# First layer 1 with two steps side by side, the shift's parts summed amid the scaling, and turns of shift add and low piece on VectorE

## The chip, the cores and the metric

One Trainium2 chip, all 8 cores, each with its own share of the tokens and no exchange between them. The time is device microseconds of the slowest core. Each core has TensorE (PE), VectorE (DVE), ScalarE (ACT), GpSimd (POOL) and SyncE (SP), which issues most of the DMAs. All times below are us unless marked ns.

## The reference

The input x is 32 x 512 tokens of 512 features, with a condition row t per sequence and a mask m over tokens. Cut to what matters here:

```python
emb = silu(t) @ ada_w + ada_b                            # shift, scale, gate_msa
norm = where(m, layernorm(x) * (1 + scale) + shift, 0)
ssm_out = where(m, mlp(norm, ssm) + mlp(norm, bwd), 0)   # two small MLPs with exact gelu
x = x + gate_msa * ssm_out
ff_ada = silu(t) @ ffada_w + ffada_b                     # shift_mlp, scale_mlp, gate_mlp
ff_norm = layernorm(x) * (1 + scale_mlp) + shift_mlp
h = gelu_tanh(ff_norm @ ff_w1 + ff_b1)                   # 512 -> 1024
return x + gate_mlp * (h @ ff_w2 + ff_b2)                # 1024 -> 512
```

Only some tokens are masked in; the MLP of the last three lines (pipe `b` in the kernel) runs over all of them.

## The kernel before

Each core has 2048 tokens in 4 tiles of 512 (J = 4 columns of 128 tokens). Products run in fp32 split into a high and a low piece: each product of two matrices is three matmuls, high by high, high by low and low by high (L960 to L962 in layer 1, L968 to L970 in layer 2). ScalarE makes the high pieces (`cut`, L429), VectorE the low pieces of data (`low_input` L590, `low_hidden` L597), GpSimd the low pieces of weights (`w1_lo` L367, `w2_lo` L371).

There is no planner: every engine has its own program in a fixed order, written by hand, and semaphores tie the programs together. The part that matters here is the first tile, pipe `b` with s = 0. Its order of work:

1. The scale and the shift come from the condition. `strips` (L898) multiplies the condition by a third of the weights and increments `parts_done`. `add_parts` (L668) on VectorE adds the bias rows, writes `whole` and increments `parts_ready`. `spread_parts` (L904) on PE sums and spreads the result to all tokens into PSUM. This runs once for the scale (bank `ps_x[0]`) and once for the shift (the first 128 columns into `ps_h[1]`, then all 512 into `ps_x[1]`); each of the three spreads increments `first_done`.
2. VectorE multiplies the four columns of the centred tile `xhat` by 1 + scale (L678, semaphore `b.scaled`), then sums the shift's parts (L668), then adds the shift to the four chunks of 128 features (L687, `b.xhat_ready`), then makes the four low pieces `y_lo` (L590, `b.y_lo_ready`).
3. PE turns the chunks: for each of the K = 4 chunks it waits for that chunk's `xhat_ready`, issues four transposes into bank `ps_o[k]` (L923), increments `x_turned` and issues one idle matmul (L871). This whole loop stands ahead of layer 1 in PE's program.
4. ScalarE copies each turned chunk as the high piece `y_hi` (L429). VectorE's low piece of a chunk waits for that.
5. Layer 1 (`layer1`) has M = 8 steps, one per 128 hidden features; each step sums K = 4 chunks of three matmuls into bank `ps_h[m % 2]`. From m = 2 on a step waits for ScalarE's high hidden piece of the step two before. The first step waits for `y_lo` chunk by chunk, and in tile 0 each step waits for its low weights (`w1_lo_ready`). After m = 1, `find_slots` issues three small matmuls (L989) whose result VectorE turns into token numbers (`find_4`, L640 to L643, `tok_ready`).
6. ScalarE takes each finished step in `cut_hidden`: two activations (L450, L451), then in tile 0 two cuts of weights. VectorE makes the low hidden piece (L597).
7. Behind layer 1 PE does the strips and spreads of four more thirds of weights (`later_strips`, `later_table`), then layer 2, which sums into `ps_o[0]` to `ps_o[3]`. The thirds come from SP (`load_third`, L259): the second is issued when the chunks are turned, the third when half of the low weights of layer 1 are done, the fourth when all of them are. The next x tile is issued when the first of these strips is done.

## Time and profile before

| what | us |
|---|---|
| median of 3 runs (249.36 to 251.21) | 249.56 |
| profiled execution | 249.37 |
| its span (slowest of 8 cores; all 246.4 to 247.5) | 247.5 |
| PE busy (1192 matmuls) | 235.8 (95%) |
| DVE busy (243 instructions) | 134.3 (54%) |
| ACT busy (148 instructions) | 86.3 (35%) |
| POOL busy (64 instructions) | 65.3 (26%) |

The profile is of one execution, on the slowest core. Starts are counted from the span's start. Matmuls are pipelined and their ends are modelled: a row of 0.39 is not the spacing of two products. A bracket behind a row says how long its engine sat idle before it and what ended that.

### The profile page before, as it was taken

To read this page: it belongs to the slowest core of one execution; us is meant where nothing else is said; L and a number is where in the kernel's file an instruction comes from. 1 tells how busy PE (TensorE), PEld (TensorE's weight loads), DVE (VectorE), ACT (ScalarE), POOL (GpSimd) and SP (SyncE) were. 2 spreads that over 40 slices of the span, in tenths; PEclk is the share of its full clock that TensorE was granted. 3 is DMA by queue.
4 is the path that set the end of the run, shared out by engine and by line. 5 is a ranking of instruction groups with operands and counts; after the bars stand their busy time and mean duration, and the time that the engine had idled before them with its cause. 6 is when DMAs were issued, how large, how long until landed. Compare 5 with 4: busy or idle time off the path is not lost.

```text
span 247.5 us, 3064 instructions; the slowest of 8 cores (246.4 to 247.5 us)
## 1 busy us (share of the span) xinstructions
PE 235.8 (95%) x1192; PEld 193.1 (78%) x1192; DVE 134.3 (54%) x243; ACT 86.3 (35%) x148; POOL 65.3 (26%) x64
## 2 busy tenths in 40 slices
PE   4968999999999999999999999999999999999991
PEld 4726788538888888887799999888888888888891
DVE  6778244649979822692538332527994282235231
ACT  3204878440010455601058852345201125440000
POOL 5204789802200220063038782060030000000000
PEclk9999999999999999999999999999999999999999
DMA  6999999299820675000410450220000004001111
GB/s 108 296 321 334 258 330 321 70 279 247 250 112 0 254 183 168 3 0 0 110 61 3 169 172 0 95 59 30 0 0 0 3 0 171 0 4 44 42 45 48
DMA packets 11924, 28.39 MB, mean 115 GB/s; under 512 B 1109, under 2 KB 2405, under 8 KB 10880
## 3 DMA queue, kind: packets, MB, share of 16 engines
q1 hardware_dynamic: 11216, 26.81, 34.7%
q0 software_dynamic: 512, 1.13, 2.1%
q8 instruction: 11, 0.18, 0.3%
q10 hardware_dynamic: 176, 0.21, 0.2%
q14 instruction: 9, 0.07, 0.1%
HBM read 22.82 MB, written 5.83 MB: 116 GB/s over the span
## 4 chain that ended last, share of the span: by engine, by line
PE 90%; DMA 4%; DVE 2%; SPq 1%; ACT 1%; issue 0%; DVEq 0%
PE ps_h L960 12%; PE ps_o L968 12%; PE ps_h L962 12%; PE ps_h L961 12%; PE ps_o L970 11%; PE ps_o L969 11%; DMA early<-in_L_cond_ffada_w 4%; PE ps_x L934 2%; PE ps_h L1031 2%; PE ps_o L1047 2%; PE ps_h L1032 2%; PE ps_h L1033 2%; PE ps_o L1046 2%; PE ps_o L1045 2%; PE ps_x L904 2%; DVE xhat L678 1%
## 5 line engine op out<-in xcount | busy, mean ns | idle before, releaser
L597 DVE TENSOR_TENSOR h_lo<-whole,h_hi 128x512 fp32r<-128x512 f32 (+1 forms) x40 | 29.2, 731 | 58.7 <-ACT h_hi L451 58.5
L968 PE MATMUL ps_o<-w_hi,h_hi 128*128 128x512 f32 (+1 forms) x128 | 50.6, 395 | 0.0
L960 PE MATMUL ps_h<-y_hi,w_hi 128*128 128x512 f32 x128 | 50.1, 392 | 0.0
L962 PE MATMUL ps_h<-y_hi,w_lo 128*128 128x512 f32 x128 | 49.8, 389 | 0.0
L961 PE MATMUL ps_h<-y_lo,w_hi 128*128 128x512 f32 x128 | 49.8, 389 | 0.0
L970 PE MATMUL ps_o<-w_hi,h_lo 128*128 128x512 f32 (+1 forms) x128 | 49.1, 384 | 0.0
L969 PE MATMUL ps_o<-w_lo,h_hi 128*128 128x512 f32 (+1 forms) x128 | 49.0, 383 | 0.0
L450 ACT ACTIVATE whole<-ps_h,b_all 128x512 f32<-128x512 f32 (+1 forms) x40 | 26.1, 653 | 56.6 <-PE ps_h L962 48.6
L962 PEld LDWEIGHTS ps_h<-y_hi,w_lo 128*128 128x128 f32 x128 | 24.0, 188 | 5.0
L960 PEld LDWEIGHTS ps_h<-y_hi,w_hi 128*128 128x128 f32 x128 | 24.0, 188 | 5.0
L961 PEld LDWEIGHTS ps_h<-y_lo,w_hi 128*128 128x128 f32 x128 | 24.0, 188 | 4.9
L970 PEld LDWEIGHTS ps_o<-w_hi,h_lo 128*128 128x128 f32 x128 | 24.1, 188 | 4.8
L968 PEld LDWEIGHTS ps_o<-w_hi,h_hi 128*128 128x128 f32 x128 | 24.1, 188 | 4.7 <-issue 0.2
L969 PEld LDWEIGHTS ps_o<-w_lo,h_hi 128*128 128x128 f32 x128 | 24.1, 188 | 4.6 <-issue 0.2
L429 ACT ACTIVATE y_hi<-ps_x 128x512 fp32r<-128x512 f32 (+1 forms) x16 | 8.8, 549 | 50.7 <-PE ps_x L934 37.7
L451 ACT ACTIVATE h_hi<-ps_h,b_all 128x512 fp32r<-128x512 f32 (+1 forms) x40 | 25.8, 644 | 0.0
L393 POOL TENSOR_TENSOR ring_lo<-raw,ring_hi 128x512 fp32r<-128x512 f32 x16 | 21.1, 1327 | 17.7 <-ACT ring_hi L429 17.7
L590 DVE TENSOR_TENSOR y_lo<-ps_x,y_hi 128x512 fp32r<-128x512 f32 (+1 forms) x16 | 10.1, 632 | 24.4 <-ACT y_hi L429 24.4
L361 POOL TENSOR_TENSOR rstd<-var_eps,minus_half 128x3 f32<-128x3 f32 (+1 forms) x10 | 8.3, 862 | 56.4 <-DVE var_eps L557 56.4
L701 DVE TENSOR_TENSOR ps_o<-ps_o,table_b 128x512 f32<-128x512 f32 (+1 forms) x16 | 10.3, 677 | 12.2 <-PE ps_o L970 12.2
L367 POOL TENSOR_TENSOR w_lo<-raw,w_hi 128x512 fp32r<-128x512 f32 x8 | 10.4, 1319 | 11.3 <-ACT w_hi L429 11.2
L429 ACT ACTIVATE w_hi<-raw 128x512 fp32r<-128x512 f32 x16 | 9.2, 628 | 9.8 <-DMA raw<-in_L_cond_ff_w 9.8
(143 smaller groups left out, 310.6 us busy)
## 6 DMA issues: line engine op xcount, KB each, us to landing
raw<-in_L_cond_ff_w SPq DMA_DIRECT2D x3, 1024.0 KB, 14.7
x_sb<-in_x SPq DMA_DIRECT2D x3, 1024.0 KB, 7.1
out<-x_sb SPq DMA_DIRECT2D x3, 1024.0 KB, 4.2
early<-in_L_cond_ffada_w SPq DMA_DIRECT2D x4, 512.0 KB, 11.3
raw<-in_L_cond_ada_w SPq DMA_DIRECT2D x2, 1024.0 KB, 12.5
raw<-in_L_cond_ssm_w SPq DMA_DIRECT2D x2, 1024.0 KB, 16.7
raw<-in_L_cond_bwd_w SPq DMA_DIRECT2D x2, 1024.0 KB, 12.4
x_sb<-in_x SPq DMA_DIRECT2D x2, 512.0 KB, 7.0
```

What stands on the lines that cost most here:

```text
L367: nc.gpsimd.tensor_tensor(w1_cut(w1_lo, m), raw_w1(m), w1_cut(w1_hi, m).bitcast(F32), ALU.subtract).then_inc(w1_lo_ready, 1)
L393: nc.gpsimd.tensor_tensor(to, ring_raw(i), cut.bitcast(F32), ALU.subtract).then_inc(ring_lo_ready, 1)
L429: return nc.scalar.activation(to, of, ACT.Copy)
L450: nc.scalar.activation(whole[:, m % 2, 0:width], summed, func, bias=b1[:, m:m + 1])
L451: nc.scalar.activation(h_hi[:, m, 0:width], summed, func, bias=b1[:, m:m + 1]).then_inc(pipe.h_hi_ready, 1)
L597: nc.vector.tensor_tensor(h_lo[:, m, 0:width], whole[:, m % 2, 0:width], h_hi[:, m, 0:width].bitcast(F32), ALU.subtract).then_inc(pipe.h_l ...
L960: nc.tensor.matmul(to, cut_hi, hi, start=(k == 0), stop=False)
L961: nc.tensor.matmul(to, cut_hi, lo, start=False, stop=False)
L962: last = nc.tensor.matmul(to, cut_lo, hi, start=False, stop=(k == K - 1))
L968: nc.tensor.matmul(to, hi, w2_hi[:, m, part], start=(m == 0), stop=False)
L969: nc.tensor.matmul(to, hi, w2_lo[:, m, part], start=False, stop=False)
L970: return nc.tensor.matmul(to, lo, w2_hi[:, m, part], start=False, stop=(m == M - 1))
```

## The change

VectorE's program for tile 0 is reordered: the sum of the shift's parts goes between the second and the third scaling, and after the scalings come shift adds 0 and 1, then low piece 0, shift add 2, low piece 1, shift add 3, low pieces 2 and 3. PE's first layer 1 gets a function of its own, `first_layer1`: its first two steps run chunk by chunk side by side, and its steps rotate over three banks (`ps_h[0]`, `ps_h[1]`, `ps_o[3]`). The slot matmuls, and VectorE's `find_4`, come after m = 2 and not after m = 1. `cut_hidden` takes the list of banks. At the end `first_layer1` waits for the high hidden piece of m = 5, the last in `ps_o[3]`. The loop of PE that turns the chunks is not touched, and no instruction that does work is added or removed.

```diff
--- before.py
+++ after.py
@@ -173,6 +173,9 @@
 
         block = ctx.enter_context(nc.Block())
 
+
+        first_banks = [ps_h[0], ps_h[1], ps_o[J - 1]]
+
         last_halves = [(ps_o[J - 1][:, 0:D // 2], slice(0, D // 2)), (ps_x[0][:, 0:D // 2], slice(D // 2, D))]
 
         def wait_alone(eng, semaphore, value):
@@ -440,13 +443,13 @@
                     act.wait_ge(pipe.x_turned, K * t + k + 1)
                     cut(y_hi[:, k, 0:width], of[banks[k]][:, 0:width]).then_inc(pipe.y_hi_ready, 1)
 
-            def cut_hidden(pipe, s, b1, func, width=W, between=lambda m: None):
+            def cut_hidden(pipe, s, b1, func, width=W, between=lambda m: None, banks=ps_h):
                 for m in range(M):
                     act.wait_ge(pipe.h_summed, M * s + m + 1)
                     if m >= 2:
 
                         act.wait_ge(pipe.h_lo_ready, M * s + m - 1)
-                    summed = ps_h[m % 2][:, 0:width]
+                    summed = banks[m % len(banks)][:, 0:width]
                     nc.scalar.activation(whole[:, m % 2, 0:width], summed, func, bias=b1[:, m:m + 1])
                     nc.scalar.activation(h_hi[:, m, 0:width], summed, func, bias=b1[:, m:m + 1]
                                          ).then_inc(pipe.h_hi_ready, 1)
@@ -476,7 +479,7 @@
                     elif i < HALF + M:
                         cut_w2(i - HALF)
 
-            cut_hidden(b, 0, b1_b, ACT.Gelu_apprx_tanh, W, cut_weights)
+            cut_hidden(b, 0, b1_b, ACT.Gelu_apprx_tanh, W, cut_weights, first_banks)
             for i in range(4):
                 act.wait_ge(mods_done, i + 1)
                 if tables[i] is scale_a:
@@ -674,22 +677,30 @@
             nc.vector.tensor_copy(b1_all[:, :], ps_h[1][:, 0:2 * M]).then_inc(b1_ready, 1)
             dve.wait_ge(first_done, 1)
             for j in range(J):
+                if j == J // 2:
+                    dve.wait_ge(parts_done, 2)
+                    add_parts(1, ps_x[1], shift_b)
                 dve.wait_ge(centred, j + 1)
                 nc.vector.scalar_tensor_tensor(out=xhat[:, j, :], in0=ps_x[0][:, :], scalar=1.0, in1=xhat[:, j, :],
                                                op0=ALU.add, op1=ALU.mult).then_inc(b.scaled, 1)
-            dve.wait_ge(parts_done, 2)
-            add_parts(1, ps_x[1], shift_b)
-            dve.wait_ge(b.scaled, J)
-            for k in range(K):
+
+            def add_shift(k):
                 dve.wait_ge(first_done, 2 if k == 0 else 3)
                 part = xhat[:, :, P * k:P * k + P]
                 shift = (ps_h[1][:, 0:P] if k == 0 else ps_x[1][:, P * k:P * k + P])
                 nc.vector.tensor_tensor(part, part, shift.rearrange("p (o n) -> p o n", o=1).to_broadcast([P, J, P]),
                                         ALU.add).then_inc(b.xhat_ready, 1)
-            low_input(b, 0, range(K), ps_o)
+
+            dve.wait_ge(b.scaled, J)
+            add_shift(0)
+            add_shift(1)
+            for k in range(K):
+                low_input(b, 0, range(K), ps_o, chunks=(k,))
+                if k + 2 < K:
+                    add_shift(k + 2)
 
             def between_0(m):
-                if m == 1:
+                if m == 2:
                     find_4()
 
             def based(t):
@@ -946,22 +957,43 @@
                                                ident[0:n, 0:n])
                 last.then_inc(a.x_turned, 1)
 
+            def add_hidden(m, k, to):
+                cut_hi, cut_lo = w1_hi[:, k, P * m:P * m + P], w1_lo[:, k, P * m:P * m + P]
+                hi, lo = y_hi[:, k, :], y_lo[:, k, :]
+                nc.tensor.matmul(to, cut_hi, hi, start=(k == 0), stop=False)
+                nc.tensor.matmul(to, cut_hi, lo, start=False, stop=False)
+                return nc.tensor.matmul(to, cut_lo, hi, start=False, stop=(k == K - 1))
+
             def layer1(pipe, s, between=lambda m: None):
                 for m in range(M):
                     if m >= 2:
                         pe.wait_ge(pipe.h_hi_ready, M * s + m - 1)
-                    if pipe is b and s == 0:
-                        pe.wait_ge(w1_lo_ready, m + 1)
                     for k in range(K):
                         if m == 0:
                             pe.wait_ge(pipe.y_lo_ready, K * s + k + 1)
-                        cut_hi, cut_lo = w1_hi[:, k, P * m:P * m + P], w1_lo[:, k, P * m:P * m + P]
-                        to, hi, lo = ps_h[m % 2][:, :], y_hi[:, k, :], y_lo[:, k, :]
-                        nc.tensor.matmul(to, cut_hi, hi, start=(k == 0), stop=False)
-                        nc.tensor.matmul(to, cut_hi, lo, start=False, stop=False)
-                        last = nc.tensor.matmul(to, cut_lo, hi, start=False, stop=(k == K - 1))
+                        last = add_hidden(m, k, ps_h[m % 2][:, :])
                     last.then_inc(pipe.h_summed, 1)
                     between(m)
+
+            def first_layer1(between):
+
+                for k in range(K):
+                    pe.wait_ge(b.y_lo_ready, k + 1)
+                    for m in range(2):
+                        if k == 0:
+                            pe.wait_ge(w1_lo_ready, m + 1)
+                        last = add_hidden(m, k, first_banks[m][:, :])
+                        if k == K - 1:
+                            last.then_inc(b.h_summed, 1)
+                for m in range(2, M):
+                    if m >= len(first_banks):
+                        pe.wait_ge(b.h_hi_ready, m - len(first_banks) + 1)
+                    pe.wait_ge(w1_lo_ready, m + 1)
+                    for k in range(K):
+                        last = add_hidden(m, k, first_banks[m % len(first_banks)][:, :])
+                    last.then_inc(b.h_summed, 1)
+                    between(m)
+                pe.wait_ge(b.h_hi_ready, M - 2)
 
             def add_products(j, m, to, part=slice(0, D)):
                 hi, lo = h_hi[:, m, P * j:P * j + P], h_lo[:, m, P * j:P * j + P]
@@ -982,7 +1014,7 @@
                         turn(turn_after.index(m))
 
             def find_slots(m):
-                if m == 1:
+                if m == 2:
                     pe.wait_ge(table_b_set, 2)
                     pe.wait_ge(col_hot_ready, 1)
                     for g in range(G):
@@ -990,7 +1022,7 @@
                                                 start=True, stop=True)
                     last.then_inc(found_ps, 1)
 
-            layer1(b, 0, find_slots)
+            first_layer1(find_slots)
             def later_strips(i):
                 strips(third_banks[i], thirds[i], (third_in[i], third_in[i]))
```

## Rows read from the trace of the kernel before

**Rows 1.** Page, part 2: granted TensorE clock, 40 slices (9 is full).

```profile
PEclk9999999999999999999999999999999999999999
```

**Rows 2.** Page, part 4: the chain that ended last, shares.

```profile
PE 90%; DMA 4%; DVE 2%; SPq 1%; ACT 1%; issue 0%; DVEq 0%
```

**Rows 3.** Chain in order of time, 15 to 85: start, us, what.

```profile
16.85 2.49 DVE xhat L678 x4
...
46.62 0.24 PE ps_h L962
46.88 0.69 ACT whole L450
```

**Rows 4.** Timeline, VectorE: start, us, engine, line, operation, [idle before].

```profile
19.25 0.68 DVE L668 TENSOR_TENSOR whole<-ps_x,table_b 128x512 f32<-128x512 f32 x1
20.58 0.69 DVE L687 TENSOR_TENSOR xhat<-xhat,ps_h 128x512 f32<-128x512 f32 x1 [0.65 <-PE ps_h L904]
21.37 1.88 DVE L687 TENSOR_TENSOR xhat<-xhat,ps_x 128x512 f32<-128x512 f32 x3
23.17 2.48 DVE L590 TENSOR_TENSOR y_lo<-ps_o,y_hi 128x512 fp32r<-128x512 f32 x4
...
32.61 0.55 DVE L642 TENSOR_REDUCE place<-finding 128x3 f32<-128x381 f32 x1
33.20 0.16 DVE L643 SCALAR_TENSOR_TENSOR tok_no<-place,ps_x 128x3 uint32<-128x3 f32 x1
```

**Rows 5.** Timeline, 15 to 24.1: matmuls and high pieces.

```profile
17.19 1.06 PE L898 MATMUL ps_x<-early,siluT 128*32 128x512 f32 x8
...
19.99 0.49 PE ps_h L904 x2
...
21.33 0.66 PE L923 MATMUL ps_o<-ident,xhat 128*128 128x128 f32 x4
...
22.02 0.60 ACT L429 ACTIVATE y_hi<-ps_o 128x512 fp32r<-128x512 f32 x1 [2.86 <-PE ps_o L923]
...
22.81 1.92 ACT L429 ACTIVATE y_hi<-ps_o 128x512 fp32r<-128x512 f32 x3 [0.20 <-PE ps_o L923]
...
23.49 0.60 PE L923 MATMUL ps_o<-ident,xhat 128*128 128x128 f32 x4
...
24.07 0.48 PE L960 MATMUL ps_h<-y_hi,w_hi 128*128 128x512 f32 x1
```

**Rows 6.** Timeline, 27 to 30: products and slot matmuls.

```profile
27.59 0.39 PE L960 MATMUL ps_h<-y_hi,w_hi 128*128 128x512 f32 x1
...
28.27 0.39 PE L960 MATMUL ps_h<-y_hi,w_hi 128*128 128x512 f32 x1
...
29.72 0.55 PE L989 MATMUL ps_x<-exact 4*128 4x128 f32 x3
```

**Rows 7.** Timeline: first hidden chunk, cuts, low weights.

```profile
27.18 0.69 ACT L450 ACTIVATE whole<-ps_h,b_all 128x512 f32<-128x512 f32 x1 [0.34 <-PE ps_h L962]
...
28.33 1.15 ACT L429 ACTIVATE w_hi<-raw 128x512 fp32r<-128x512 f32 x2
...
29.04 5.48 POOL L367 TENSOR_TENSOR w_lo<-raw,w_hi 128x512 fp32r<-128x512 f32 x4 [1.17 <-ACT w_hi L429]
```

**Rows 8.** Line 259: issues of thirds, times to landing.

```profile
L259 SPq DMA_DIRECT2D raw<-in_L_cond_ada_w x2: 367/368/368, 27.9 to 34.5; - x2
...
DMA to landing us min/median/max: 10.4/14.6/16.0
```

**Rows 9.** DMA issues, 10 to 60: KB each, us to landing.

```profile
x_sb<-in_L_cond_ffada_w SPq DMA_DIRECT2D x1, 1024.0 KB, 16.0
```

**Rows 10.** Timeline, 48 to 71: strips of the last third.

```profile
50.77 1.07 PE L898 MATMUL ps_x<-raw,siluT 128*32 128x512 f32 x8
```

**Rows 11.** Stretches: us, five engines busy, granted clock, DMA share, GB/s.

```profile
12.00:14.00 2.00, 0.67 (x4) 0.14 (x4) 1.96 (x6) 0.00 (x0) 0.81 (x2) 1.00 1.04 316
...
22.00:24.00 2.00, 2.00 (x19) 1.90 (x19) 2.00 (x5) 1.73 (x3) 0.00 (x0) 1.00 1.02 354
```

## The prediction

> **What bounds the kernel now.** I read the page's slices first [rows 1]: TensorE's granted clock stands at its upper level, 2.4 GHz, in all forty of them. Then the shares of the chain that ended last [rows 2]: PE holds 90% of it, VectorE 2%, a DMA at the start 4%. So a change pays only where that chain is not a matmul stream, and the chain in order of time says where the edited code lies on it [rows 3]: the four scalings of xhat (16.85 to 19.34), later the matmuls of the first layer 1 up to 46.86, and from 46.88 ScalarE with the last hidden chunk. The stretch from 16.85 to 24.07, where layer 1 begins, is therefore worth its full length: whatever moves the first product moves the end.
>
> The reader is to see three things in the timelines of that stretch. VectorE [rows 4] sums the shift's parts at 19.25, behind the scalings, adds the shift to chunk 0 at 20.58 and to chunks 1 to 3 from 21.37 without a pause, and then makes the four low pieces from 23.17. Its instructions of 0.68 start 0.60 apart: three in 1.88, four in 2.48. PE [rows 5] turns chunk 0 at 21.33, the last chunk at 23.49, and issues the first product at 24.07, 0.58 after the last turn began. By then the first low piece is done (23.17 + 0.68 = 23.85), so low pieces do not hold PE: the fourth turn does, and behind that the fourth shift add. In layer 1 itself [rows 6] three products take 0.68 (27.59 to 28.27), 0.227 each, and the only hole is the one of the three slot matmuls (29.72, next product 30.20).
>
> **The change, part by part.** Times of the changed kernel are estimates on the clock of this profile. T0 is the start of the first shift add, 20.58 now.
>
> *The sum of the parts amid the scaling.* Nothing is added; one instruction moves ahead of two. The strips that it needs end at 17.19 + 1.06 = 18.25 [rows 5], and VectorE follows a PE sum by about 0.10 (19.99 + 0.49 = 20.48, the shift add at 20.58 [rows 4, 5]): 18.35. Two scalings fill VectorE until 16.85 + 1.20 = 18.05, so it idles 0.30. The sum goes from 18.35, the other two scalings at 18.95 and 19.55, the last ends at 20.23. The wait for the last scaling used to lie under the sum; now it is bare, and two linked steps show its price: 32.61 + 0.55 = 33.16 to 33.20, 0.04 [rows 4]. T0 becomes 20.28. The spread of the shift does not bind: before, its first part is used 1.33 after the sum began (19.25 to 20.58) and its second 2.12 after (21.37), so 19.68 and 20.47 now, and the second is wanted at T0 + 0.60 = 20.88. Gain: 0.30. Bounds: 0 (the wait for the strips takes it all) and 0.61 (no idling: five slots of 0.60 from 16.85, then 0.08 and 0.04, T0 at 19.97). I take 0.30, as both of its ends stand in rows.
>
> *Turns of shift and low piece.* No instruction is added or removed; four shift adds and four low pieces remain, in the order shift 0, shift 1, low 0, shift 2, low 1, shift 3, low 2, low 3. Low 0 waits for ScalarE's high piece, and shift 2 and 3 are queued behind that wait. The high piece of chunk 0 ends at 22.02 + 0.60 = 22.62 [rows 5], that is T0 + 2.04; VectorE is free from T0 + 1.20, so it now idles about 0.8. Low 0 starts at T0 + 2.09, shift 2 at + 2.69, low 1 at + 3.29, shift 3 at + 3.89, ending at + 4.57. Low 1 does not wait: before, the second high piece ends at 22.81 + 0.60 = 23.41, T0 + 2.83 [rows 5], and its shift add comes no later now.
>
> Who waits for shift 3? PE. The loop that turns the four chunks is not in the diff; it stands ahead of layer 1 in PE's program, and its fourth step waits for the fourth shift add. PE turned chunk 0 at 0.06 after its shift add ended (20.58 + 0.69 = 21.27 to 21.33), and the first product follows 0.58 after the last turn: T0 + 4.57 + 0.06 + 0.58 = T0 + 5.21. Before it was 24.07 − 20.58 = 3.49. Loss: 1.72. The cheapest that this can be is what stands there with slots of 0.60; the dearest has each of the three alternating steps wait for the full 0.69 of the one before, + 0.27. Rows decide for 0.60, as the step from the last shift add to the first low piece (21.37 + 1.20 = 22.57 to 23.17) is such a change of kind.
>
> The rows [rows 4] show the next VectorE instruction starting 0.08 before the last one ends. [...]
>
> *Two steps side by side.* The same 96 products; only their order in the first 24 changes, with the bank changing every three, as layer 2 does now. I cost it at nothing, because the pieces are all there in time: a chunk's six products take 6 × 0.227 = 1.36, and low 2 and low 3 are ready about 0.3 and 1.4 after the first product (low 3 is last: its turn begins at T0 + 4.63, its high piece ends 1.29 later by 21.33 to 22.62 [rows 5], its low piece 0.75 after that, T0 + 6.7), wanted at 2.7 and 4.1. Without that cover low 3 would cost its excess. The slot matmuls leave the same hole one step later.
>
> *The third bank.* It removes a wait that costs nothing now, since no product waits for ScalarE. But both first sums now come late together: the first after 21 products and not 12. ScalarE began the first hidden chunk 3.11 after layer 1 began, spends 1.15 on it and 1.15 on two cuts of weights [rows 7]; now it begins after about 21 × 0.227 + 0.39 = 5.16 and finishes high piece 0 at 6.3, high piece 1 at 8.6 after the start. The fourth and fifth steps want them at 36 × 0.227 + 0.85 = 9.0 and 11.7. Slack 2.7 and 3.1, so nothing. The low weights of GpSimd, done at 29.04 + 5.48 = 34.52 now [rows 7], come about 3.4 later in all (1.4 from the start, 2.0 from ScalarE), 37.9; the last step that needs them starts near 47 − 2.7 + 1.4 = 45.6. Nothing.
>
> *What is queued behind.* SP issues the last third of weights when those low weights are done, at 34.5 now [rows 8], so at 37.9. With the 10.4 of the quickest landing it arrives at 48.3; its strips run at 50.77 now [rows 10], 52.2 then. Slack 3.9. The next x tile is issued after strips behind layer 1 and shifts with it.
>
> *Sum.* − 0.30 + 1.72 = + 1.42. From 46.88 on the chain runs ScalarE, VectorE, PE without a transfer ending last, so the shift reaches the end. The profiled execution took 249.37 (span 247.5): 250.8. The median of the runs shown, 249.56, lies 0.19 above it: 251.0. Its own bounds: − 0.61 + 1.72 = + 1.1 and 0 + 1.72 + 0.27 = + 2.0, so 250.7 to 251.6.
>
> **The rivals.** *A: layer 1 starts on the first low piece.* This is what side by side could give if turns did not stand in front: T0 + 2.09 + 0.68 + 0.22 (23.85 to 24.07) = 23.27, 0.80 earlier, 248.8. For it: the low piece is really there by then. Against: PE's rows come in program order, four turns and then products [rows 5], and no edit moves a turn. Chance 0.06.
>
> *B: the delay is absorbed*, because something else ends last behind layer 1: 249.6. For it: a transfer of weights lands somewhere before 50.77. Against: ScalarE takes the last sum at 46.88, at once when PE's product ends [rows 3]. Chance 0.06.
>
> *C: TensorE's clock falls*, the other side. From T0 + 0.75 to T0 + 5.2 PE would do only turns and idle matmuls, with a pause of more than 1 us between turn 1 and turn 2; if it enters layer 1 at 1.2 GHz, every us there costs half a us. All 24 first products at that level cost 24 × 0.227 = 5.4 more: 256.4. It decides (slower by over 1%, 252.06) from 2.2 us at the lower level on. Against: from 12 to 14 PE was busy 0.67 of 2.00 and the grant stayed at 1.00, and so it did over the turns from 22 to 24 [rows 11]. The Trainium skill (TensorE: Matmul & The Clock Gate, Part 4: PE-mode transpose) says that transposes do not count as busy PE in the same way, which speaks for this rival; the rows of 22 to 24 do not bear it out. Chance 0.07.
>
> *D: the last third lands late*, also the other side. Issued at 37.9, it takes 10.4 to 16.0 [rows 8]; at 16.0 it lands at 53.9, 1.7 after its strips are due, in front of layer 2 on PE: 252.7. It decides from a landing of 15.4 on. Against: the 16.0 is that of the first of the four thirds [rows 9], issued behind the big loads of the start, and the queue is emptier at 38. Chance 0.05.
>
> **How the numbers follow.** The forecast keeps 0.76, A and B 0.06 each, C 0.07, D 0.05. About 1% is what a measurement of this kernel can tell from no change. Faster by over 1% (under 247.1): A ends short of it, so 0.02, a third of A for a gain that I do not see. Slower by over 1%: C, D and 0.03 of the forecast for waits in the turn-taking beyond its bounds, 0.15. Within 1%: 0.83. The range takes in B (down to 249.4, the lower runs of no change) and the forecast, and goes up to 252.2, where D begins to count; A and most of C and D stay out, 0.17.
>
> **What would show it.** In the changed profile: VectorE's part sum between second and third scaling, after 0.3 idle; the first shift add near 20.3; VectorE idle about 0.8 before the first low piece, waiting for ScalarE; PE pausing over 1 us between second and third turn; the first product at about 25.5, 0.58 after the fourth turn; no pause in layer 1 but the slot matmuls'; the last hidden chunk on ScalarE at 48.3. A first product before 24 would prove me wrong on the turns (A); a first product near 25.5 with an unchanged end, B; a grant under 1.00 after 21, C; strips that wait for a DMA after 50, D.

## The result, and the profile after

| kernel | us, median (lowest to highest) | executions |
|---|---|---|
| before | 251.08 (249.36 to 251.86) | 6 |
| changed | 271.66 (270.91 to 271.77) | 6 |

The ratio is 1.085, with an interval of 1.0784 to 1.0916. The change costs 20.6 us (271.66 − 251.08). The forecast was 251.0, with 252.2 as the upper end of its range. The prediction is wrong, and by far.

I call a pair of cores (0 and 1, 2 and 3, 4 and 5, 6 and 7) "fallen" in an execution when the mean granted clock of both its cores is under 0.95. All six executions of the changed kernel have one or more fallen pairs; of the 87 executions of the kernel before (6 in the table above, 81 in the experiments) 4 have one. The ratios of the experiments leave such executions out (and one more of e4_woven), but for that of g2_late_slots, all of whose executions have them.

The first view is the list of cores of the changed kernel's profiled execution: span, and mean granted clock of TensorE. Cores 2 and 3 form the fallen pair.

```profile
core 0: 248.7 us, clock 0.995
core 1: 248.1 us, clock 0.998
core 2: 269.5 us, clock 0.887
core 3: 269.8 us, clock 0.885
core 4: 252.0 us, clock 0.982
core 5: 248.6 us, clock 0.997
core 6: 250.9 us, clock 0.993
core 7: 249.2 us, clock 0.999
```

Six of the eight cores end between 248.1 and 252.0; two need 20 us more. Over all six executions the 26 fallen cores have a median span of 269.1, and the 13 cores with a mean clock of 0.995 or more have 248.8. So 20.3 us belong to the clock of the fallen pairs and to nothing that every core does.

The page's granted clock in 40 slices (part 2, core 3) and the shares of the chain that ended last (part 4) follow. They answer to [rows 1] and [rows 2].

```profile
PEclk9999888888888888888888888888999999999998
...
PE 90%; DVE 4%; DMA 3%; SPq 0%; issue 0%; ACT 0%
```

A slice is 6.75 us (269.8 / 40). The grant is full for four of them, to 27, below full for the next 24, to 189, and full again up to the last. The shares of the chain hardly move (PE 90% in both, VectorE 4% where it was 2%): the chain is the same matmul stream, run slower. Nothing in this view says *why*; a reader who looks only at shares finds no fault in the kernel.

The next view is a table of stretches of core 3: start and end, length, the busy time of PE, PEld, DVE, ACT and POOL, the granted clock, the DMA share and GB/s. It answers to [rows 11].

```profile
22.00:24.00 2.00, 0.89 (x9) 0.69 (x7) 1.33 (x3) 1.20 (x2) 0.00 (x0) 1.00 0.97 302
24.00:26.00 2.00, 1.67 (x13) 1.49 (x14) 1.82 (x3) 0.70 (x2) 0.00 (x0) 1.00 1.03 309
26.00:28.00 2.00, 2.00 (x11) 1.62 (x10) 0.72 (x2) 2.00 (x4) 0.91 (x1) 1.00 1.12 362
28.00:30.00 2.00, 2.00 (x10) 1.69 (x9) 0.00 (x0) 0.60 (x2) 1.62 (x2) 1.00 0.99 222
30.00:32.00 2.00, 2.00 (x9) 1.66 (x9) 0.00 (x0) 0.91 (x2) 0.00 (x0) 0.82 1.06 193
...
185.00:190.00 5.00, 5.00 (x21) 4.16 (x20) 0.69 (x1) 2.38 (x4) 1.45 (x2) 0.81 0.30 82
190.00:195.00 5.00, 5.00 (x24) 4.13 (x23) 3.80 (x7) 1.91 (x4) 0.00 (x0) 1.00 0.00 0
```

The fall does not come in the pause. It comes at 30, when PE has been full for 4 us, in the middle of layer 1, and it goes at 190 with PE as full as before (5.00 of 5.00 in both rows). Before, the stretch from 22 to 24 had PE busy for 2.00 of 2.00 [rows 11]; now it is 0.89.

What the level costs can be read from the spacing of the products on core 3 (the timeline of PE: start, length, line):

```profile
29.36 0.39 PE L963 MATMUL ps_h<-y_hi,w_hi 128*128 128x512 f32 x1
...
30.04 0.43 PE L963 MATMUL ps_h<-y_hi,w_hi 128*128 128x512 f32 x1
...
31.61 0.43 PE L963 MATMUL ps_o<-y_hi,w_hi 128*128 128x512 f32 x1
...
32.39 0.43 PE L963 MATMUL ps_o<-y_hi,w_hi 128*128 128x512 f32 x1
```

Three products take 0.68 at full clock, as in [rows 6], and 0.78 after the fall: 0.260 each for 0.227. Over the 160 us from 30 to 190 that is 160 × (1 − 0.227 / 0.260) = 20.3 us, which is what the fallen cores trail the others by.

Ahead of layer 1 the changed kernel did what was forecast. This is the timeline of core 3 there: start, length, engine, line, and the idle time before it. It answers to [rows 4, 5].

```profile
17.21 1.29 DVE L684 SCALAR_TENSOR_TENSOR xhat<-ps_x,xhat 128x512 f32<-128x512 f32 x2 [1.20 <-PE ps_x L915]
18.68 0.69 DVE L671 TENSOR_TENSOR whole<-ps_x,table_b 128x512 f32<-128x512 f32 x1 [0.18 <-PE ps_x L909]
19.29 1.28 DVE L684 SCALAR_TENSOR_TENSOR xhat<-ps_x,xhat 128x512 f32<-128x512 f32 x2
20.61 0.69 DVE L691 TENSOR_TENSOR xhat<-xhat,ps_h 128x512 f32<-128x512 f32 x1
21.35 0.66 PE L934 MATMUL ps_o<-ident,xhat 128*128 128x128 f32 x4 [0.57 <-DVE xhat L691]
22.06 0.60 PE L934 MATMUL ps_o<-ident,xhat 128*128 128x128 f32 x4
22.67 0.69 DVE L593 TENSOR_TENSOR y_lo<-ps_o,y_hi 128x512 fp32r<-128x512 f32 x1 [0.78 <-ACT y_hi L432]
24.01 0.66 PE L934 MATMUL ps_o<-ident,xhat 128*128 128x128 f32 x4 [1.12 <-DVE xhat L691]
25.20 0.66 PE L934 MATMUL ps_o<-ident,xhat 128*128 128x128 f32 x4 [0.32 <-DVE xhat L691]
25.84 0.48 PE L963 MATMUL ps_h<-y_hi,w_hi 128*128 128x512 f32 x1
```

VectorE idles 0.78 for the first high piece. PE stands 1.12 ahead of the third turn and 0.32 ahead of the fourth, each time for a shift add. The first product comes 5.23 behind the first shift add, where 5.21 was worked out.

### The profile page after: what moved, and what is told of

Its sections match the earlier page's. It is cut to its first block, busy times and chain, and to the rows that moved or that the text cites. A ratio compares the mean times of both kernels' runs of the same rounds, so it can differ in the third digit from the quotient of the medians.

```text
span 269.8 us, 3064 instructions; the slowest of 8 cores (248.1 to 269.8 us)
## 1 busy us (share of the span) xinstructions
PE 257.1 (95%) x1192; PEld 210.5 (78%) x1192; DVE 134.4 (50%) x243; ACT 86.2 (32%) x148; POOL 66.2 (25%) x64
## 3 DMA queue, kind: packets, MB, share of 16 engines
q0 software_dynamic: 512, 1.12, 2.0%
## 4 chain that ended last, share of the span: by engine, by line
PE 90%; DVE 4%; DMA 3%; SPq 0%; issue 0%; ACT 0%
PE ps_o L1000 12%; PE ps_o L1001 11%; PE ps_o L1002 11%; PE ps_h L963 11%; PE ps_h L964 11%; PE ps_h L965 11%; DMA x_sb<-in_x 3%; PE ps_x L945 2%; PE ps_o L1077 2%; PE ps_o L1078 2%; PE ps_h L1065 2%; PE ps_h L1064 2%; PE ps_h L1063 2%; PE ps_o L1079 2%; PE ps_x L915 1%; PE ps_x L909 1%
## 5 line engine op out<-in xcount | busy, mean ns | idle before, releaser
L1000 PE MATMUL ps_o<-w_hi,h_hi 128*128 128x512 f32 (+1 forms) x128 | 53.5, 418 | 0.0
L1002 PE MATMUL ps_o<-w_hi,h_lo 128*128 128x512 f32 (+1 forms) x128 | 51.8, 405 | 0.0
L1001 PE MATMUL ps_o<-w_lo,h_hi 128*128 128x512 f32 (+1 forms) x128 | 51.8, 405 | 0.0
L453 ACT ACTIVATE whole<-ps_h,b_all 128x512 f32<-128x512 f32 (+1 forms) x38 | 24.7, 650 | 67.6 <-PE ps_h L965 57.2
L1002 PEld LDWEIGHTS ps_o<-w_hi,h_lo 128*128 128x128 f32 x128 | 26.0, 203 | 5.1
L1000 PEld LDWEIGHTS ps_o<-w_hi,h_hi 128*128 128x128 f32 x128 | 26.0, 203 | 5.0 <-issue 0.3
L1001 PEld LDWEIGHTS ps_o<-w_lo,h_hi 128*128 128x128 f32 x128 | 26.1, 204 | 4.8 <-issue 0.3
L965 PEld LDWEIGHTS ps_h<-y_hi,w_lo 128*128 128x128 f32 x120 | 24.7, 206 | 5.1
L963 PEld LDWEIGHTS ps_h<-y_hi,w_hi 128*128 128x128 f32 x120 | 24.7, 206 | 5.0
L396 POOL TENSOR_TENSOR ring_lo<-raw,ring_hi 128x512 fp32r<-128x512 f32 x16 | 21.0, 1318 | 24.1 <-ACT ring_hi L432 24.0
L454 ACT ACTIVATE h_hi<-ps_h,b_all 128x512 fp32r<-128x512 f32 (+1 forms) x38 | 24.4, 642 | 0.0
```

The source lines that it names most:

```text
L396: nc.gpsimd.tensor_tensor(to, ring_raw(i), cut.bitcast(F32), ALU.subtract).then_inc(ring_lo_ready, 1)
L453: nc.scalar.activation(whole[:, m % 2, 0:width], summed, func, bias=b1[:, m:m + 1])
L454: nc.scalar.activation(h_hi[:, m, 0:width], summed, func, bias=b1[:, m:m + 1]).then_inc(pipe.h_hi_ready, 1)
L963: nc.tensor.matmul(to, cut_hi, hi, start=(k == 0), stop=False)
L965: return nc.tensor.matmul(to, cut_lo, hi, start=False, stop=(k == K - 1))
L1000: nc.tensor.matmul(to, hi, w2_hi[:, m, part], start=(m == 0), stop=False)
```

## The experiments

After the result my theory was the pause: VectorE's turns make PE stand for 1.12 and 0.32 us shortly before its dense products, and the clock falls a few us into those. The rivals were the other things that the change does to the start of layer 1: two steps side by side with the bank changing every three products, the third bank, the slot matmuls moved one step later, the part sum, and, last, VectorE's new order itself.

The kernels ran in five groups, each on a chip of its own (numbered 1 to 5 here) with the kernel before beside them. Under "full-clock cores" stands the median span of all cores of the kernel with a mean granted clock of 0.995 or more. It is what the kernel takes where nothing falls. A count of 0 on a chip on which no other form of the change falls says little.

| chip | kernel | us, median | executions with a fallen pair | full-clock cores |
|---|---|---|---|---|
| 1 | before | 249.93 | 1 of 25 | 247.0 |
| 1 | e1_parts | 250.01 | 0 of 10 | 246.6 |
| 1 | e2_turns | 252.3 | 0 of 4 | 248.45 |
| 1 | e3_side | 250.12 | 0 of 10 | 247.4 |
| 1 | e4_woven | 251.11 | 0 of 10 | 247.9 |
| 2 | before | 249.8 | 0 of 10 | 247.0 |
| 2 | f1_all | 271.26 | 3 of 4 | 248.9 |
| 2 | f2_filled | 251.29 | 0 of 7 | 248.8 |
| 2 | f3_late_sum | 271.42 | 4 of 6 | 249.2 |
| 2 | f4_steps | 271.14 | 4 of 5 | 248.4 |
| 3 | before | 249.76 | 1 of 17 | 247.1 |
| 3 | g1_turns | 271.79 | 8 of 8 | 248.3 |
| 3 | g2_late_slots | 272.24 | 7 of 7 | 248.15 |
| 3 | g3_early_slots | 271.56 | 10 of 14 | 248.3 |
| 3 | g4_all | 271.78 | 8 of 8 | 248.9 |
| 4 | before | 251.19 | 1 of 13 | 247.4 |
| 4 | h1_turns_filled | 271.58 | 3 of 4 | 248.75 |
| 4 | h2_pause_turn | 271.83 | 5 of 5 | 248.35 |
| 4 | h3_pause_product | 252.48 | 2 of 11 | 248.3 |
| 4 | h4_turns | 271.54 | 5 of 6 | 248.75 |
| 5 | before | 250.01 | 1 of 16 | 247.0 |
| 5 | k1_all_filled | 253.32 | 1 of 10 | 248.8 |
| 5 | k2_turns_filled | 252.2 | 1 of 7 | 248.3 |

### Chip 1: the parts of the change, one by one

**e1_parts**: the kernel before with the part sum amid the scaling, and nothing else.

```diff
             for j in range(J):
+                if j == J // 2:
+                    dve.wait_ge(parts_done, 2)
+                    add_parts(1, ps_x[1], shift_b)
                 dve.wait_ge(centred, j + 1)
```

> The kernel before with one edit of the change: the sum of the shift's parts between the second and third scaling. The changed kernel gained 0.34 us there (3.39 from first scaling to first shift add, 3.73 before). Theory P (PE's pauses before layer 1 bring the grant of 0.81): PE pauses no longer than before, so no core falls to 0.81; -0.3 us. Theory S (the side by side order brings it): the same, -0.3 us. Theory L (it is the later start of layer 1, whatever stands before it): the same. All three: 0.998 to 1.000 of the time before.

Ratio 1.0015 (0.9985 to 1.0045), no pair fallen. On full-clock cores it is 0.4 shorter than before, near the 0.30 that the forecast gave; at the median of the slowest of eight cores that does not show. No kernel fell on this chip but the one before, once, so this run does not acquit the part sum; f3_late_sum and h2_pause_turn, which fall without it, show that the fall does not need it.

**e2_turns**: all of VectorE's edits (part sum, turns), layer 1 as before.

```diff
-            for k in range(K):
...
-            low_input(b, 0, range(K), ps_o)
+            add_shift(0)
+            add_shift(1)
+            for k in range(K):
+                low_input(b, 0, range(K), ps_o, chunks=(k,))
+                if k + 2 < K:
+                    add_shift(k + 2)
```

> All of VectorE's edits, with PE's first layer 1 and its two banks as before. PE pauses about 1.1 us before the third turn and 0.3 before the fourth, and layer 1 starts 1.5 us later. Theory P and theory L: some cores fall to a granted clock of 0.81 a few us after layer 1 starts, in each execution; about 270 us, 1.08. Theory S: no core falls; + 1.5 us, 1.006.

Ratio 1.0106 (1.0056 to 1.0156), full-clock cores + 1.45, where − 0.30 + 1.72 = + 1.42 was forecast for these edits. The clock did not fall in 4 executions here. On chips 3 and 4 the same kernel fell in 13 of 14, so how readily a core falls differs by chip or by hour, and a count of 0 on this chip acquits nothing by itself.

**e3_side**: the edits of PE and ScalarE alone (side by side, third bank, slots a step later); VectorE as before. Against the changed kernel:

```diff
-                if j == J // 2:
-                    dve.wait_ge(parts_done, 2)
-                    add_parts(1, ps_x[1], shift_b)
...
-                low_input(b, 0, range(K), ps_o, chunks=(k,))
+            low_input(b, 0, range(K), ps_o)
```

> PE's and ScalarE's edits alone (first_layer1 with its three banks, slot matmuls one step later), VectorE in the order of before. Layer 1 starts as before, after turns without a pause. Theory S: cores fall to 0.81, about 270 us, 1.08. Theories P and L: no core falls; the same 96 products, so 1.000 within 0.3%.

Ratio 1.0017 (0.9998 to 1.0036). Full-clock cores + 0.4, which the forecast did not have: it had costed these edits at nothing. The trace names the place; the section on the prediction shows it. Whether these edits alone can draw the clock down is not shown, as they ran on this chip only.

**e4_woven**: the changed kernel with the third and fourth turn moved into layer 1, behind the products of the chunk before, and without their idle matmuls. This is rival A made real.

```diff
-            for k in range(K):
+            def turn_first(k):
...
+            for k in range(2):
+                turn_first(k)
...
                 for k in range(K):
+                    if 1 <= k < K - 1:
+                        turn_first(k + 1)
                     pe.wait_ge(b.y_lo_ready, k + 1)
```

> The changed kernel with the third and fourth turns of PE moved into first_layer1, ahead of the second and third chunk's products, without their idle matmuls. By the rows layer 1 starts with the first low piece, about 3.0 us after the first shift add, near 23.3 and not 25.6; no pause from there but about 0.2 for the last low piece. Theory P: the only pause is about 1 us ahead of the first product, so it may fall or not; theory S: cores fall to 0.81, about 269 us; theory L: none falls, since it starts earlier than before; then about 0.8 us less than before, 0.997.

Ratio 1.0043 (1.0009 to 1.0078). The timeline of PE on core 0:

```profile
22.53 0.50 PE L966 MATMUL ps_h<-y_hi,w_hi 128*128 128x512 f32 x1 [0.53 <-DVE y_lo L593]
...
24.04 0.60 PE L934 MATMUL ps_o<-ident,xhat 128*128 128x128 f32 x4
...
25.86 0.60 PE L934 MATMUL ps_o<-ident,xhat 128*128 128x128 f32 x4
...
29.14 0.40 PE L968 MATMUL ps_h<-y_hi,w_lo 128*128 128x512 f32 x1
```

and of PE on core 0 of the kernel before:

```profile
23.78 0.47 PE L960 MATMUL ps_h<-y_hi,w_hi 128*128 128x512 f32 x1
...
29.12 0.39 PE L962 MATMUL ps_h<-y_hi,w_lo 128*128 128x512 f32 x1
```

Layer 1 does start 1.25 earlier (22.53 for 23.78), of which 0.24 is the scaling's own earlier start in this trace (16.32 for 16.56). The last of its 24 first products starts where it did (29.14 for 29.12), which is 0.26 later counted from the scaling, because two turns and the waits for the low pieces now lie between them. What side by side could give, chunk by chunk, is eaten by the chain of shift add, turn, high piece and low piece of each chunk.

### Chip 2: the whole change, and one thing taken out at a time

**f1_all** is the changed kernel, as the measure of this chip. **f2_filled** is the same with idle matmuls behind the second and third turn, so that PE has work where it stood.

```diff
-                idle_matmuls(1)
+                idle_matmuls((1, 6, 2, 1)[k])
```

> The changed kernel again, on the chip on which its parts run. Theory I (the fall to 0.81 needs PE's pauses before layer 1 and the side by side order together): cores fall to 0.81 in most executions, about 271 us, 1.08. Theory C (it belongs to the chip or the moment of the first measurement, not to the change; the kernel before fell in 1 of 25): no fall in most, + 1.5 us, 1.006.

> The changed kernel with 6 and 2 idle matmuls in place of 1 and 1 behind the second and third turn, so that PE does not pause there. Theory I: no core falls, + 1.5 us, 1.006. A rival inside I (the side by side order with any late start is enough): it falls as the changed kernel does. Theory C: as the changed kernel, whatever that is here.

The changed kernel fell in 3 of 4 executions, the filled one in 0 of 7; its ratio to before is 1.0087 (1.0051 to 1.0124). PE on core 0 of the filled kernel:

```profile
21.62 0.60 PE L934 MATMUL ps_o<-ident,xhat 128*128 128x128 f32 x4
22.05 1.50 PE L882 MATMUL ps_h<-ident 128*128 128x128 f32 x12
23.56 0.66 PE L934 MATMUL ps_o<-ident,xhat 128*128 128x128 f32 x4
...
25.40 0.48 PE L963 MATMUL ps_h<-y_hi,w_hi 128*128 128x512 f32 x1
```

The third turn starts 1.94 behind the second, as in the changed kernel (24.01 − 22.06 = 1.95), so the turns did not move in time; only the hole is gone. That spoke strongly for the pause on this chip.

**f3_late_sum**: the changed kernel with the part sum back behind the scalings. **f4_steps**: the changed kernel with the first two steps one after the other, three banks kept.

```diff
-                if j == J // 2:
-                    dve.wait_ge(parts_done, 2)
-                    add_parts(1, ps_x[1], shift_b)
+            dve.wait_ge(parts_done, 2)
+            add_parts(1, ps_x[1], shift_b)
```

```diff
-                for k in range(K):
-                    pe.wait_ge(b.y_lo_ready, k + 1)
-                    for m in range(2):
...
+                for m in range(2):
+                    pe.wait_ge(w1_lo_ready, m + 1)
+                    for k in range(K):
```

> The changed kernel with the sum of the shift's parts back behind the four scalings. Theory I: falls as the changed kernel does, since pauses and order are kept, and 0.3 us more. If it does not fall where the changed kernel does, the sum's place takes part. Theory C: + 1.8 us, 1.007.

> The changed kernel with the first two steps one after the other, each over its four chunks, on the same three banks. Theory I: no core falls, + 1.5 us, 1.006. If it falls, the order of the products takes no part, and the third bank or the late slot matmuls would. Theory C: + 1.5 us, 1.006.

Both fall like the whole change (4 of 6, 4 of 5). So neither the early sum nor the side-by-side order is needed for the fall. On full-clock cores the late sum costs 0.3 over f1_all, and the steps one after the other save 0.5.

### Chip 3: the slot matmuls

**g1_turns** is e2_turns again and **g4_all** the changed kernel again, on one chip. **g2_late_slots** is g1_turns with the slot matmuls a step later, and **g3_early_slots** is f4_steps with them a step earlier.

```diff
-                if m == 1:
+                if m == 2:
```

> All of VectorE's edits alone again, now beside the changed kernel on one chip: PE's pauses stand, slot matmuls after step 1, two banks. Theory P (PE's pauses ahead of the dense products are enough): cores fall to 0.81 as often as in the changed kernel. Theory H (pauses, and no hole in the products until the slot matmuls after step 2): no core falls, since the slot matmuls' hole of 0.8 us comes 5.5 us after layer 1 starts; + 1.6 us. Theory B (pauses and the third bank): no core falls, + 1.6 us.

> As the kernel with VectorE's edits alone, with the slot matmuls (and VectorE's step behind them) after step 2; two banks. Theory P and theory H: cores fall to 0.81 in most executions, about 270 us. Theory B: none falls, + 1.6 us.

> The changed kernel with its first two steps one after the other on three banks, and the slot matmuls back after step 1. Theory P and theory B: cores fall to 0.81 in most executions, about 270 us. Theory H: none falls, + 1.6 us.

> The changed kernel, as the control on this chip. All three theories: cores fall to 0.81 in most executions, about 271 us. If none falls here, the chip decides and the other three say nothing.

VectorE's edits alone fall in 8 of 8, with the slots late in 7 of 7 (and there 52 of 56 cores; ratio 1.0898, 1.0861 to 1.0936, fallen executions alone), with the slots early and three banks in 10 of 14, the whole change in 8 of 8. The place of the slot matmuls is not the cause, and layer 1 needs no edit at all for the fall: VectorE's edits are enough.

### Chip 4: a pause and nothing else

**h1_turns_filled**: VectorE's edits alone, filled as in f2_filled. **h2_pause_turn**: the kernel before, VectorE untouched, with one wait put into PE's loop of turns. **h3_pause_product**: the kernel before, with a wait between the last turn and layer 1. **h4_turns** is e2_turns a third time.

```diff
 h2_pause_turn
                 pe.wait_ge(b.xhat_ready, k + 1)
+                if k == 2:
+                    pe.wait_ge(b.y_lo_ready, 1)
...
 h3_pause_product
+            pe.wait_ge(b.y_lo_ready, 3)
             layer1(b, 0, find_slots)
```

> VectorE's edits alone (the part sum amid the scaling, the turns of shift and low piece), first layer 1 as before, and behind the second and third group of transposes 6 and 2 idle products where 1 and 1 stood, so that TensorE has work in the 1.12 and 0.32 us in which it waited. If the pause ahead of the dense products is the cause: the granted clock holds at 1.00, undisturbed cores stay near 248.3 and the time is about 250.8, 20 us under the same kernel without the filling. If VectorE's own order (low pieces spread over layer 1) draws the clock down by itself: 271 to 272 as without it.

> The kernel before, VectorE's order untouched; TensorE alone is made to wait for the first low piece ahead of its third group of transposes, so that it pauses about 1.0 us there and layer 1 starts about as much later. If the pause is enough: the granted clock falls to 0.81 in a pair of cores a few us into layer 1 in most executions, and the time is about 271. If it takes VectorE's order too: no fall, and the pause costs at most itself, 249.8 to 250.8.

> The kernel before, with TensorE made to wait for the third low piece after its fourth group of transposes, so that it pauses about 1.0 us right before the first dense product instead of between transposes. If a pause anywhere just ahead of the dense products is enough: the granted clock falls in a pair of cores, about 271. If it has to lie between the transposes, with light work behind it: no fall, at most 250.8.

> VectorE's edits alone, not filled: the measure on this chip beside which the three others are read. If this chip behaves as the one on which they gave 271.8: the granted clock falls in a pair of cores in nearly every execution, 271 to 272. If it behaves as the one on which they gave 252.3: no fall, and the other three tell nothing of the cause.

PE on core 4 of h2_pause_turn, and the stretches of that core:

```profile
21.98 0.66 PE L925 MATMUL ps_o<-ident,xhat 128*128 128x128 f32 x4
22.48 0.39 PE L871 MATMUL ps_h<-ident 128*128 128x128 f32 x2
23.87 0.63 PE L925 MATMUL ps_o<-ident,xhat 128*128 128x128 f32 x4 [1.00 <-DVE y_lo L590]
...
25.14 0.48 PE L962 MATMUL ps_h<-y_hi,w_hi 128*128 128x512 f32 x1
```

```profile
22.00:24.00 2.00, 0.99 (x8) 0.83 (x8) 2.00 (x4) 1.08 (x2) 0.00 (x0) 1.00 0.92 289
...
30.00:32.00 2.00, 2.00 (x9) 1.39 (x9) 0.23 (x1) 1.49 (x4) 1.90 (x2) 0.81 1.04 246
```

This is the run that decides whether a pause can do it. With one wait of 1.00 us on PE, in a kernel that is otherwise the one before, pairs fall in 5 of 5 executions, beside 1 of 13 without it; in the traced one cores 4 to 7 go to 0.81 at 29 to 30. 271.83 − 251.19 = 20.6, of which 0.95 is the pause itself (248.35 − 247.4 on full-clock cores) and the rest the clock. Behind the pause PE goes on as before: the first product comes 0.58 after the fourth turn (24.56 to 25.14), as in [rows 5]. So a pause at that place is enough, on this chip.

PE on core 0 of h3_pause_product, at the first product:

```profile
25.48 0.50 PE L960 MATMUL ps_h<-y_hi,w_hi 128*128 128x512 f32 x1 [0.79 <-DVE y_lo L590]
```

h3_pause_product has a somewhat shorter pause (0.79) and about the same late start of layer 1 (248.3 on full-clock cores, 248.35 in h2_pause_turn), but the pause is right in front of the first product: 2 of 11, ratio 1.0043 (1.0016 to 1.007). So a late start is not enough, and the pause counts for much less there. Its two falls are one more than the kernel before had on this chip, too few to tell from chance.

h1_turns_filled went against my theory: 3 of 4, although PE has no pause there (the idle matmuls behind the second turn end at 23.51 on core 0, the third turn starts at 23.53). On this chip h4_turns fell in 5 of 6, so filling helped little or nothing. The trace of h1_turns_filled is of the one execution that did not fall, so where its falls begin is not shown.

### Chip 5: the two filled kernels side by side

**k1_all_filled** is f2_filled again, **k2_turns_filled** is h1_turns_filled again.

> The changed kernel with TensorE's two pauses ahead of layer 1 filled, again; in its first run no core's clock fell in 7 executions, beside 3 of 4 for the changed kernel on that chip. If filling the pauses holds the clock: none or one in all executions, about 251.3. If that first result was the chip's and filling does nothing: the clock falls here in at least half of them, about 271, wherever the kernel beside it (VectorE's edits alone, filled) falls too.

> VectorE's edits alone with the pauses filled, again, on one chip with the whole change filled; in its first run the clock fell in 3 of 4. If filling does nothing, or needs the side-by-side order to help: the clock falls in at least half of the executions, about 271.6. If its falls came of that chip: none or one here, about 251.

1 of 10 and 1 of 7, where the kernel before fell in 1 of 16. So the filled kernels fall seldom on this chip too, in either form of layer 1, and the 3 of 4 on chip 4 are the exception. No unfilled form of the change ran on this chip, so it may be one that resists, like chip 1. Counted over all chips: with VectorE's turns unfilled and all four turns ahead of layer 1, 55 of 68 executions fell (f1, f3, f4, the four of chip 3, e2, h4 and the six of the changed kernel); with the holes filled 5 of 28; the kernel before 4 of 87. These counts mix chips, and are to be read with that: on chip 2 the fall goes with the hole (11 of 15 unfilled, 0 of 7 filled), on chip 4 it does not (5 of 6 and 3 of 4).

What is settled: VectorE's edits alone bring the fall (chips 3 and 4), and a pause between the turns alone brings it too (chip 4). What is not: whether the pause is the way, or the only way, by which VectorE's new order draws the clock down, and how a pause does it. h1_turns_filled on chip 4 says that there can be more; no further kernel tried what.

## Why the prediction was wrong

**The step that failed** is the weighing of rival C, *TensorE's clock falls*: the sum priced PE's later start at its length, + 1.72, and what the pause does to the clock at nothing. The rival was named with its cause, the "pause of more than 1 us between turn 1 and turn 2", and given 0.07, on the strength of [rows 11]: the grant "stayed at 1.00" over light stretches of the kernel before. Two things were wrong with that. First, the rows of 12 to 14 and 22 to 24 tell of the clock *in* a light stretch, and the fall does not come there: the stretch with the pause has 1.00 here as well, and the fall comes 4 us into the dense products behind it. No row showed dense products close behind a pause of PE: the kernel before has a pause of 1.09, but it ends at 19.99, 4 us ahead of the first product, where the pause of 1.12 here ends 1.8 us ahead of it. Secondly the price. I priced all 24 first products at 1.2 GHz, + 5.4 us. The level was 0.81 of 2.4 GHz and it lasted some 160 us: + 20.3. The rival was priced as a low clock at the entry of layer 1 that is over after 24 products; this one comes later and stays. That a pause can draw the clock down was right (h2_pause_turn); the kind of fall, its moment, its length and its chance were wrong.

Nor can the rows of one core in one execution speak for every core. In the changed kernel, ahead of all edited code, PE was busy for 0.95 of 2.00 on core 4 and for 0.78 on core 3 from 12 to 14, both at a grant of 1.00. These are the next stretches of the two, core 4 first:

```profile
14.00:16.00 2.00, 1.86 (x5) 0.19 (x5) 1.00 (x3) 0.00 (x0) 0.00 (x0) 0.53 1.02 352
...
14.00:16.00 2.00, 1.21 (x5) 0.28 (x5) 2.00 (x5) 0.00 (x0) 0.00 (x0) 1.00 1.01 344
```

Core 4 went down to 0.50 until about 21, the 1.2 GHz that rival C named, and core 3 did not. Core 4 has no other low stretch before 248, and its span is 252.0 where full-clock cores have 248.8. One or two cores show this in the traces of ten of the kernels, none of them a core that falls to 0.81: it is another event.

The Trainium skill (TensorE: Matmul & The Clock Gate, Part 1) tells of a peak-current limiter that takes a whole die to 13/16 of the clock, which is 0.81, once three of its cores run dense matmuls, and holds it while that load lasts. The level agrees with the rows. The rest does not, and the rows decide: here pairs of cores fall and not a die, the kernel before runs dense products on all eight cores without a fallen pair in 83 of 87 executions, and the grant returns at 190 while PE is as busy as before.

**The other steps**, on full-clock cores, where nothing falls:

*The sum amid the scaling*: from the first scaling to the first shift add 3.40 now (17.21 to 20.61), 3.73 before [rows 3, 4]. Gain 0.33 for 0.30. The wait for the strips was 0.18 for 0.30.

*Turns of shift and low piece*: low 0 at T0 + 2.06 (2.09 forecast), first product at T0 + 5.23 (5.21). Right, with slots of 0.60.

*Two steps side by side, third bank*: "nothing" was wrong by about 0.5. The low weights of GpSimd come later, as forecast (the last of layer 1 starts at 36.4 on core 0, 32.9 before), and their slack was checked against layer 1 and against the last third of weights; it was not checked against VectorE. GpSimd, ScalarE and VectorE on core 0 of the changed kernel, with the last hidden chunk:

```profile
42.35 7.62 POOL L374 TENSOR_TENSOR w_lo<-raw,w_hi 128x512 fp32r<-128x512 f32 x5
...
48.06 0.69 ACT L453 ACTIVATE whole<-ps_h,b_all 128x512 f32<-128x512 f32 x1 [1.45 <-PE ps_h L965]
...
49.35 1.17 DVE L600 TENSOR_TENSOR h_lo<-whole,h_hi 128x512 fp32r<-128x512 f32 x1 [1.76 <-ACT h_hi L454]
...
49.94 1.71 POOL L377 TENSOR_TENSOR table_a<-table_a,table_b 128x512 f32<-128x512 f32 x1
50.62 0.69 DVE L671 TENSOR_TENSOR whole<-ps_o,table_b 128x512 f32<-128x512 f32 x1
```

and on core 0 of the kernel before:

```profile
46.21 1.73 POOL L374 TENSOR_TENSOR table_a<-table_a,table_b 128x512 f32<-128x512 f32 x1
...
47.90 0.69 DVE L597 TENSOR_TENSOR h_lo<-whole,h_hi 128x512 fp32r<-128x512 f32 x1 [1.09 <-ACT h_hi L451]
48.68 0.69 DVE L668 TENSOR_TENSOR whole<-ps_o,table_b 128x512 f32<-128x512 f32 x1
```

Before, GpSimd is past its weights and ends the instruction behind them (46.21 + 1.73 = 47.94) as the last hidden low piece starts at 47.90; now its weights run to 49.97 and that next instruction from 49.94, both over the piece, which takes 1.17 for 0.69. From its start to the tables' part sum it is 1.27 now and 0.78 before: 0.49 on the path. e3_side, which has these edits alone, shows the same 1.17 and ends 0.4 later on full-clock cores; f4_steps, with the two steps one after the other, shows 0.69 again and ends 0.5 earlier than f1_all. The Trainium skill (SBUF — State Buffer, section Who interferes with whom) says that a VectorE instruction with two inputs in SBUF contends with a GpSimd instruction that reads SBUF; these rows agree with it, 1.17 beside one and 0.69 without.

*The sum* on full-clock cores: 248.8 − 247.0 = + 1.8, where + 1.42 was forecast; with the missed 0.49 it would have been + 1.9. Rivals A and B did not come: the first product was late, and the delay reached the end. D did not show either: on core 0 the strips of the last third start at 52.42, where 52.2 was forecast for them, without a wait for a transfer.

## What to carry to other kernels

A wait on TensorE shortly ahead of dense products can have two prices: its own length, which a timeline gives, and the granted clock behind it, which no row of the kernel before showed here; in h2_pause_turn 1 us of the first brought 20 us of the second, and right ahead of the first product (h3_pause_product) mostly nothing. When an edit opens such a hole, look at the granted clock of every core over the whole span after it, run it more than once and on more than one chip, and price a fall by what it costs where it occurs (three of the four falls of the kernel before came out near 270, 19 to 20 us over its median). Where work comes later on an engine that nothing waits for, check what it now runs beside, not only who waits for it.

## What the runs showed of the hardware that was not expected

The grant has a level of 0.81 here, beside 1.00 and the 0.50 that a single core shows for some us ahead of layer 1 (core 4 of the changed kernel). It falls to 0.81 for two neighbouring cores together, some 4 to 9 us into dense products, and goes 159 to 164 us later with PE still full: so in all 30 fallen cores of the traces, whether the fall began near 30 or near 34 (core 3 of the changed kernel: 0.82 in 30 to 32, 0.81 in 185 to 190, 1.00 in 190 to 195). What ends it is not shown. Not every execution, core or chip does it: VectorE's edits alone fell in 0 of 4, 8 of 8 and 5 of 6 executions on three chips. In single executions a pair had a mean clock of 0.82 over the whole span, and the time was 282 to 286 us: once in k1_all_filled and once in the kernel before beside it. No trace shows these two.
